# A language-model tower on one core: GpSimd's order of stages changed, its sixteen indirect DMAs of a turn at other places

## The chip, the core and the metric

The kernel runs on one core of one Trainium2 chip. Its engines are TensorE (matmul, PE in the profile), VectorE (DVE), ScalarE (ACT), GpSimd (POOL) and SyncE (SP, which here only issues DMAs). Each engine runs its own instruction stream in order; semaphores order the engines against each other. The metric is the device time of one execution in microseconds, lower is better.

## What is computed

One decoder layer over 32 sequences of 512 tokens, width 256: an embedding with a LoRA part, layer norm, attention in 16 heads of width 16 (a local window of 64 tokens to either side, and a second softmax over the first 64 keys, mixed by a gate), a residual, a second layer norm, and a feed-forward part of 8 experts, of which each token takes two, with a capacity.

```python
orig_out = jnp.take(emb_weight, input, axis=0)
a_rows = jnp.moveaxis(jnp.take(lora_A, input, axis=1), 0, -1)
h = orig_out + jnp.einsum('bsr,dr->bsd', a_rows, lora_B) * SCALING
# attention of _layernorm(h)
scores = jnp.where(local_mask, jnp.einsum('bhqd,bhkd->bhqk', q, k) * scale, -jnp.inf)
attn_local = jnp.einsum('bhqk,bhkd->bhqd', jax.nn.softmax(scores, axis=-1), v)
attn_global = softmax(q . k[:64]) . v[:64]
out = (1.0 - gate) * attn_local + gate * attn_global
h = h + out @ Wout + bout
# experts of x2 = _layernorm(h)
k_probs, k_idx = jax.lax.top_k(jax.nn.softmax(x2 @ router_w.T), 2)   # then a rank in the expert's queue, and a capacity
h = h + x2 + sum of k_probs * (silu(x2 @ w1[e]) @ w2[e])
```

## The kernel before

The program has three parts: a setup, a loop over the 32 sequences (embedding, attention and routing, here called the attention part), and the expert part. The change lies in the attention part alone.

**The attention part is a software pipeline written out by hand.** `ORDER` has one table for each engine. An entry is (flag, stage, argument); the flag says of which sequence, relative to the turn i: old i-3, past i-2, prev i-1, cur i, nxt i+1, far i+2, next i+3. `order(name)` runs the turns and yields an engine's stages in the table's sequence. No scheduler moves anything afterwards: each engine executes exactly its table, and waits where a stage waits on a semaphore. The tables of two engines need not be in step: GpSimd's last third of turn i (from select 0 of nxt on) runs in the first half of TensorE's turn i+1.

**A sequence's attention** goes by quarters g = 0 to 3 of four heads. A quarter has five score tiles, numbered 5g to 5g+4, four local and one global. For each tile TensorE computes `max` (scores in one layout, L670 to L692), VectorE reduces it to row maxima (L951, L955) and cuts them into bf16 terms (L966 to L974), TensorE turns them round (`m_rows`, L778) and computes `exp` (the scores transposed, less the maxima, L712 and L719); ScalarE exponentiates (L864, L868) into the tile `pl`. GpSimd's `sel` (select) then zeroes what lies outside the window with two affine selects (L541, L543), and TensorE multiplies by the values (`out`, L740 for local tiles, L745 for global ones). Out group 3g waits for selects 5g and 5g+1, group 3g+1 for 5g+2 and 5g+3.

**The mixing** of local and global parts, one of four token blocks q at a time, is the stage `mix`: TensorE transposes (L788) into both banks of `psX`; VectorE takes a reciprocal (`rsum`, L1050), multiplies by the gate (`coef`, L1055) and multiplies the block (L1060), which frees both banks (semaphore `o_read`); GpSimd adds the two halves (L574). VectorE's table places coef of block 2 behind max 17 and, behind it, two short operations (`gate2`, L1099, and a routing step, L1005) ahead of L1060. TensorE's m_rows 2 stands behind mix 2 and max 18 in its table and takes a bank of `psX` that mix 2 used, so it waits for L1060 of block 2.

**GpSimd's stages in a turn**: sixteen selects; four `qk3` (L581, a bf16 remainder of q and k, waiting for ScalarE's qk2); four `hold` (L587); four `residual` (L591); four `mix` adds; and sixteen indirect DMAs: eight `gather` (L555 LoRA rows, L558 embedding rows, two for each token block, for sequence i+3) and eight `scatter` (L565, a slot-table entry of 128 tokens each, for a sequence whose routing VectorE has finished). An indirect DMA occupies GpSimd while it is issued; the transfer then runs in a queue of its own.

Lines that wait on these stages:

```python
pool.wait_ge(exp_done, JOBS * s + arg + 1)                      # sel, for ScalarE
pe.wait_ge(sel_done, SELECTS * s + 4 * g + 2 * (k + 1))         # out, for sel
pe.wait_ge(rows_in, GATHERS * (s + 1))                          # embed, for the eight gathers
need(dve, entry_out, GATHERS * s)                               # rank 4, for the scatters of the sequence before
need(dve, attn_done, QB * s + q - 1)                            # L1060, for GpSimd's mix two blocks back
sp.wait_ge(made, 4 * s + 2 * (part + 1))                        # qk_write, for qk1, qk2, qk3
```

Of the kernel before, what the change touches and what calls it, by code (L numbers as in the profile page):

```python
# [89 lines left out]
def build(nc, x, emb, lora_a, lora_b, wqkv, bqkv, wout, bout, wg, bg, rw, w1, w2, y):  # L90
# [20 lines left out]
    with outer:  # L111
# [226 lines left out]
        with ExitStack() as mem:  # L338
# [23 lines left out]
            qk3 = tmp("qk3", [P, 4, T], BF16)  # L362
# [11 lines left out]
            mix = tmp("mix", [P, 2, 2, H, HD])  # L374
# [118 lines left out]
                ("past", "rank", 2), ("prev", "router", None), ("nxt", "max", 8), ("far", "stats1", 1), ("nxt", "max", 9),  # L493
            )
            ORDER["pool"] = (
                ("cur", "sel", 8), ("nxt", "hold", 1), ("nxt", "hold", 2), ("nxt", "hold", 3), ("cur", "sel", 10), ("cur", "sel", 11),
                ("old", "scatter", 4), ("cur", "sel", 12), ("cur", "sel", 13), ("next", "gather", 0), ("next", "gather", 1),
                ("next", "gather", 2), ("old", "scatter", 5), ("old", "scatter", 6), ("old", "scatter", 7), ("cur", "sel", 15),
                ("prev", "residual", 0), ("cur", "sel", 16), ("cur", "sel", 17), ("next", "gather", 3), ("prev", "residual", 1),
                ("cur", "sel", 18), ("prev", "residual", 2), ("prev", "residual", 3), ("nxt", "sel", 0), ("far", "qk3", 0),  # L500
                ("far", "qk3", 1), ("past", "scatter", 0), ("far", "qk3", 2), ("far", "qk3", 3), ("nxt", "sel", 1), ("nxt", "sel", 2),
                ("nxt", "sel", 3), ("next", "gather", 4), ("cur", "mix", 0), ("cur", "mix", 1), ("next", "gather", 5), ("nxt", "sel", 5),
                ("nxt", "sel", 6), ("cur", "mix", 2), ("next", "gather", 6), ("next", "gather", 7), ("cur", "mix", 3), ("nxt", "sel", 7),
                ("past", "scatter", 1), ("far", "hold", 0), ("past", "scatter", 2), ("past", "scatter", 3),
            )
            ORDER["sp"] = (
                ("nxt", "load", 1), ("cur", "m_in", 3), ("nxt", "hold", None), ("nxt", "load", 2), ("nxt", "m_out", 0),
# [1112 lines left out]
```

## Time and profile before

| | us |
|---|---|
| median of 3 runs | 3931.46 (3919.7 to 3950.34) |
| the profiled execution's own time | 3929.91 |
| its span | 3928.1 |
| TensorE busy | 3515.9 |
| GpSimd busy | 2305.2 |
| VectorE busy | 2296.0 |
| ScalarE busy | 1989.1 |

The span runs from the first to the last instruction on the core; the time of the same execution is 1.8 us longer. TensorE's busy time counts the matmuls with modelled ends; the granted clock is given as a share of full speed (1.00 is 2.4 GHz, 0.50 is 1.2 GHz), so 0.76 over a stretch means that part of it ran at the lower level. A row of a timeline has its start, its length, the engine, the line and the operation, and in brackets how long the engine was idle before it and what ended that. A wait row has the waiting line, who was waited for, the total, the number of waits and the longest.

### The profile page before, as it was taken

How to read it: one execution, taken by the hardware profiler on the slowest of the kernel's cores; microseconds unless marked ns; L12 is line 12 of the kernel's file. 1: busy time of each engine (PE TensorE's matmuls, PEld its weight loads, DVE VectorE, ACT ScalarE, POOL GpSimd, SP SyncE). 2: the span in 40 equal slices, each digit the busy share in tenths (PEclk: the TensorE clock that was granted, in tenths of full speed). 3: DMA queues.
4: the chain of work that ended last, by engine and by line, in shares of the span. 5: the costliest groups of instructions: out<-in, count | busy, mean ns of one | idle time of the engine just before them, and what ended most of it. 6: DMA issues, size and time to landing. Idle time of an engine off the chain costs nothing. (4 is left out here: it accounts for less than half of the span.)

```text
span 3928.1 us, 119187 instructions
## 1 busy us (share of the span) xinstructions
PE 3515.9 (90%) x47729; PEld 2848.6 (73%) x47730; DVE 2296.0 (58%) x5585; ACT 1989.1 (51%) x3119; POOL 2305.2 (59%) x2659
## 2 busy tenths in 40 slices
PE   2799888989899898989899849999999998999998
PEld 1466555656565665656566539999999998999998
DVE  4577777787877777677777534343434344343333
ACT  0466665666666565656556524444434444444343
POOL 2466776777776777677676645444444444444444
PEclk8799999999999998899989969999999999999999
DMA  4444544444454454444445323232323233222222
GB/s 107 148 150 129 145 133 142 134 145 140 144 141 143 126 144 138 123 144 133 143 135 145 80 82 59 46 69 47 70 46 67 46 69 66 48 49 47 44 44 40
DMA packets 240810, 397.78 MB, mean 101 GB/s; under 512 B 34692, under 2 KB 148820, under 8 KB 240244
## 3 DMA queue, kind: packets, MB, share of 16 engines
q1 hardware_dynamic: 167908, 299.07, 25.6%
q0 software_dynamic: 70512, 91.16, 13.6%
q8 instruction: 323, 5.29, 0.6%
q10 hardware_dynamic: 1952, 1.31, 0.2%
q14 instruction: 115, 0.94, 0.1%
HBM read 198.55 MB, written 192.88 MB: 100 GB/s over the span
## 5 line engine op out<-in xcount | busy, mean ns | idle before, releaser
L1332 POOL DMA_INDIRECT out_y<-out_t,tok_out x264 | 424.9, 1610 | 763.4 <-DMA out_y<-out_t,tok_out 409.9
L1478 ACT ACTIVATE act<-psS 128x512 f32<-128x512 f32 x528 | 316.0, 599 | 906.5 <-PE psS L1406 905.7
L1540 DVE TENSOR_TENSOR h_lo<-act,h_hi 128x512 fp32r<-128x512 f32 x528 | 367.2, 695 | 584.3 <-ACT h_hi L1479 584.3
L864 ACT ACTIVATE pl<-psS 128x896 f32<-128x896 f32 x512 | 468.4, 915 | 291.5 <-PE psS L712 285.1
L1441 PE MATMUL psO<-w_hi,h_hi 128*128 128x256 f32 x2112 | 598.6, 283 | 0.0
L1441 PE MATMUL psO<-w_lo,h_hi 128*128 128x256 f32 x2112 | 588.9, 279 | 0.0
L1441 PE MATMUL psO<-w_hi,h_lo 128*128 128x256 f32 x2112 | 587.7, 278 | 0.0
L541 POOL TENSOR_SCALAR_AFFINE_SELECT pl<-pl 128x512 f32<-128x512 f32 x512 | 334.4, 653 | 385.7 <-ACT pl L864 384.4
L1406 PE MATMUL psS<-xg_hi,w_hi 128*128 128x256 f32 x1984 | 551.8, 278 | 0.0
L1406 PE MATMUL psS<-xg_hi,w_lo 128*128 128x256 f32 x1984 | 551.5, 278 | 0.0
L1406 PE MATMUL psS<-xg_lo,w_hi 128*128 128x256 f32 x1984 | 551.4, 278 | 0.0
L951 DVE TENSOR_REDUCE negm<-psS 128x4 f32<-128x640 f32 x512 | 416.6, 814 | 206.1 <-PE psS L686 198.4
L1441 PEld LDWEIGHTS psO<-w_hi,h_hi 128*128 128x128 f32 x2112 | 397.1, 188 | 0.0
L1441 PEld LDWEIGHTS psO<-w_lo,h_hi 128*128 128x128 f32 x2112 | 397.1, 188 | 0.0
L1441 PEld LDWEIGHTS psO<-w_hi,h_lo 128*128 128x128 f32 x2112 | 395.5, 187 | 0.0
L1406 PEld LDWEIGHTS psS<-xg_hi,w_hi 128*128 128x128 f32 x1984 | 375.0, 189 | 0.0
L1406 PEld LDWEIGHTS psS<-xg_lo,w_hi 128*128 128x128 f32 x1984 | 372.6, 188 | 0.0
L1406 PEld LDWEIGHTS psS<-xg_hi,w_lo 128*128 128x128 f32 x1984 | 372.4, 188 | 0.0
L1572 DVE TENSOR_SCALAR out_t<-psO,wt_all 128x256 f32<-128x256 f32 x264 | 127.8, 484 | 358.3 <-PE psO L1441 357.0
L543 POOL TENSOR_SCALAR_AFFINE_SELECT pl<-pl 128x512 f32<-128x512 f32 x512 | 326.1, 637 | 0.0
L1479 ACT ACTIVATE h_hi<-psS 128x512 fp32r<-128x512 f32 x528 | 313.1, 593 | 0.0
L1297 POOL DMA_INDIRECT xg<-x_rows,tok_in x245 | 259.0, 1057 | 74.8 <-issue 73.9
(230 smaller groups left out, 7918.0 us busy)
## 6 DMA issues: line engine op xcount, KB each, us to landing
qk_scr<-qk SPq DMA_DIRECT2D x64, 768.0 KB
Q<-qk_scr SPq DMA_DIRECT2D x128, 384.0 KB, 4.6
K<-qk_scr SPq DMA_DIRECT2D x128, 384.0 KB, 5.6
qk_scr<-qk SPq DMA_DIRECT2D x64, 512.0 KB
qk_scr<-qk SPq DMA_DIRECT2D x64, 256.0 KB
h_rows<-held SPq DMA_DIRECT2D x32, 512.0 KB
hb<-h_rows SPq DMA_DIRECT2D x32, 512.0 KB, 5.3
out_y<-h SPq DMA_DIRECT2D x32, 512.0 KB
```

The costliest lines, as they stand in the source:

```text
L541: pool.affine_select(out=cols[:, :, 0:P], in_=cols[:, :, 0:P], compare_op=ALU.is_ge, fill=0.0, base=0, pattern=[[0, 4], [1, P]], channel_m ...
L543: pool.affine_select(out=cols[:, :, P:WIN], in_=cols[:, :, P:WIN], compare_op=ALU.is_ge, fill=0.0, base=0, pattern=[[0, 4], [-1, P]], chan ...
L864: act.activation(pl[:, v, half, :, lo:hi], psS[:, 0:2, lo:hi], ACT.Exp, scale=SCALE).then_inc(exp_done, 1)
L951: dve.tensor_reduce(negm[:, g, 0, v, :, 2 * half:2 * half + 2], psS[:, 2:4, 0:2 * BAND].rearrange("p a (q u) -> p a q u", u=BAND), AX.X, A ...
L1297: pool.indirect_dma_start(out=rows[:, s, :], out_offset=None, in_=x2_rows[:, :], in_offset=bass.IndirectOffsetOnAxis(ap=tokens[:, s:s + 1] ...
L1332: pool.indirect_dma_start(out=y[:, :], in_=out_t[:, tile.out, s, :], in_offset=None, out_offset=bass.IndirectOffsetOnAxis(ap=tok_out[:, ti ...
L1406: last = pe.matmul(psS[:, f // 2, (f % 2) * 256:(f % 2) * 256 + cols], w[:, tile.par, k, fs], x[:, k, 0:cols], start=(k == 0 and n == 0), ...
L1441: last = pe.matmul(psO[:, s, 0:D], h_[:, f, ts], w[:, tile.par, f, :], start=(f == 0 and n == 0), stop=(f == FT - 1 and n == 2))
L1478: act.activation(act32[:, b, :, 0:cols], src, ACT.Silu)
L1479: act.activation(h_hi[:, 2 * b:2 * b + 2, 0:cols], src, ACT.Silu).then_inc(silu_done, 1)
L1540: dve.tensor_tensor(h_lo[:, 2 * b:2 * b + 2, 0:cols], act32[:, b, :, 0:cols], h_hi[:, 2 * b:2 * b + 2, 0:cols].bitcast(F32), ALU.subtract) ...
L1572: dve.tensor_scalar(out_t[:, tile.out, s, :], psO[:, s, 0:D], wt_all[:, bass.ds(tile.h0 + s, 1)], None, ALU.mult).then_inc(out_done, 1)
```

## The change

Only the table `ORDER["pool"]` is written anew. It holds the same 48 entries with other places; the only flag that changes is that scatter 3 of a sequence is executed one turn later (an entry of past becomes one of old). Every stage keeps its instructions and its waits, and the tables of the other engines are the same.

```diff
--- before.py
+++ after.py
@@ -493,15 +493,16 @@
                 ("past", "rank", 2), ("prev", "router", None), ("nxt", "max", 8), ("far", "stats1", 1), ("nxt", "max", 9),
             )
             ORDER["pool"] = (
-                ("cur", "sel", 8), ("nxt", "hold", 1), ("nxt", "hold", 2), ("nxt", "hold", 3), ("cur", "sel", 10), ("cur", "sel", 11),
-                ("old", "scatter", 4), ("cur", "sel", 12), ("cur", "sel", 13), ("next", "gather", 0), ("next", "gather", 1),
-                ("next", "gather", 2), ("old", "scatter", 5), ("old", "scatter", 6), ("old", "scatter", 7), ("cur", "sel", 15),
-                ("prev", "residual", 0), ("cur", "sel", 16), ("cur", "sel", 17), ("next", "gather", 3), ("prev", "residual", 1),
-                ("cur", "sel", 18), ("prev", "residual", 2), ("prev", "residual", 3), ("nxt", "sel", 0), ("far", "qk3", 0),
-                ("far", "qk3", 1), ("past", "scatter", 0), ("far", "qk3", 2), ("far", "qk3", 3), ("nxt", "sel", 1), ("nxt", "sel", 2),
-                ("nxt", "sel", 3), ("next", "gather", 4), ("cur", "mix", 0), ("cur", "mix", 1), ("next", "gather", 5), ("nxt", "sel", 5),
-                ("nxt", "sel", 6), ("cur", "mix", 2), ("next", "gather", 6), ("next", "gather", 7), ("cur", "mix", 3), ("nxt", "sel", 7),
-                ("past", "scatter", 1), ("far", "hold", 0), ("past", "scatter", 2), ("past", "scatter", 3),
+                ("cur", "sel", 8), ("old", "scatter", 3), ("old", "scatter", 4), ("nxt", "hold", 1), ("old", "scatter", 5),
+                ("old", "scatter", 6), ("nxt", "hold", 2), ("nxt", "hold", 3), ("cur", "sel", 10), ("cur", "sel", 11),
+                ("cur", "sel", 12), ("cur", "sel", 13), ("cur", "sel", 15), ("prev", "residual", 0), ("cur", "sel", 16),
+                ("cur", "sel", 17), ("prev", "residual", 1), ("old", "scatter", 7), ("next", "gather", 0), ("next", "gather", 1),
+                ("cur", "sel", 18), ("next", "gather", 2), ("prev", "residual", 2), ("prev", "residual", 3), ("next", "gather", 3),
+                ("next", "gather", 4), ("nxt", "sel", 0), ("next", "gather", 5), ("far", "qk3", 0), ("next", "gather", 6),
+                ("far", "qk3", 1), ("next", "gather", 7), ("far", "qk3", 2), ("past", "scatter", 0), ("far", "qk3", 3),
+                ("nxt", "sel", 1), ("nxt", "sel", 2), ("nxt", "sel", 3), ("cur", "mix", 0), ("cur", "mix", 1), ("nxt", "sel", 5),
+                ("nxt", "sel", 6), ("cur", "mix", 2), ("past", "scatter", 1), ("past", "scatter", 2), ("cur", "mix", 3),
+                ("nxt", "sel", 7), ("far", "hold", 0),
             )
             ORDER["sp"] = (
                 ("nxt", "load", 1), ("cur", "m_in", 3), ("nxt", "hold", None), ("nxt", "load", 2), ("nxt", "m_out", 0),
```

The order of GpSimd's instructions shows the two places where most changes. In the rows AFFINE_SELECT are the two instructions of a select, L581 (after: L582) is qk3, the DMAs onto `la` and `emb_t` are gathers, those onto `slot_table` scatters, and `attn<-mix` is the mix. (Lines of the changed kernel from 507 on have a number higher by one.)

GpSimd before, from select 0 through the four qk3 to select 1, in a turn in the middle:

```order
L541 AFFINE_SELECT pl<-pl 128x4x128
L543 AFFINE_SELECT pl<-pl 128x4x128
L581 TENSOR_TENSOR qk<-qk_rest,qk 128x512 x2
L565 DMA slot_table<-entry,slot_i 41984x2
L581 TENSOR_TENSOR qk<-qk_rest,qk 128x512 x2
L541 AFFINE_SELECT pl<-pl 128x4x128
L543 AFFINE_SELECT pl<-pl 128x4x128
```

GpSimd in the changed kernel, from select 0 through the four qk3 to select 1:

```order
L542 AFFINE_SELECT pl<-pl 128x4x128
L544 AFFINE_SELECT pl<-pl 128x4x128
L559 DMA emb_t<-in_L_tok_emb_weight,id_cur 128x256
L582 TENSOR_TENSOR qk<-qk_rest,qk 128x512
L556 DMA la<-lora_rows,id_cur 128x16
L582 TENSOR_TENSOR qk<-qk_rest,qk 128x512
L559 DMA emb_t<-in_L_tok_emb_weight,id_cur 128x256
L582 TENSOR_TENSOR qk<-qk_rest,qk 128x512
L566 DMA slot_table<-entry,slot_i 41984x2
L582 TENSOR_TENSOR qk<-qk_rest,qk 128x512
L542 AFFINE_SELECT pl<-pl 128x4x128
L544 AFFINE_SELECT pl<-pl 128x4x128
```

Three gathers have come between select 0 and select 1, one behind the select and the others among the qk3; the scatter there stays, one qk3 later.

GpSimd before, from behind select 3 through mixes 0 and 1 and selects 5 and 6 to mix 2:

```order
L555 DMA la<-lora_rows,id_cur 128x16
L574 TENSOR_TENSOR attn<-mix 128x256 x2
L558 DMA emb_t<-in_L_tok_emb_weight,id_cur 128x256
L541 AFFINE_SELECT pl<-pl 128x4x128
L543 AFFINE_SELECT pl<-pl 128x4x128
L541 AFFINE_SELECT pl<-pl 128x4x128
L543 AFFINE_SELECT pl<-pl 128x4x128
L574 TENSOR_TENSOR attn<-mix 128x256
```

GpSimd in the changed kernel, the same place and what follows mix 2:

```order
L575 TENSOR_TENSOR attn<-mix 128x256 x2
L542 AFFINE_SELECT pl<-pl 128x4x128
L544 AFFINE_SELECT pl<-pl 128x4x128
L542 AFFINE_SELECT pl<-pl 128x4x128
L544 AFFINE_SELECT pl<-pl 128x4x128
L575 TENSOR_TENSOR attn<-mix 128x256
L566 DMA slot_table<-entry,slot_i 41984x2 x2
```

The two gathers ahead of and behind the mixes 0 and 1 are gone, so that selects 1 to 3, mixes 0 and 1 and selects 5 and 6 stand without a DMA between them; behind mix 2 are now two scatters where two gathers were.

## Rows read from the trace of the kernel before

**Rows 1.** Head of the profile page.

```profile
span 3928.1 us, 119187 instructions
```

**Rows 2.** Stretches: length, busy (instructions) of PE, PEld, DVE, ACT, POOL; clock; DMA.

```profile
257.40:2137.50 1880.10, 1695.28 (x30138) 1122.21 (x30133) 1424.73 (x3724) 1148.79 (x1652) 1353.54 (x1807) 0.94 0.48 139
...
987.50:1052.40 64.90, 57.30 (x1084) 37.67 (x1077) 51.97 (x142) 40.97 (x59) 48.80 (x66) 1.00 0.52 146
1052.40:1119.60 67.20, 60.89 (x1083) 39.97 (x1076) 51.35 (x129) 40.98 (x59) 49.46 (x66) 0.92 0.46 136
```

**Rows 3.** Waits of TensorE from 257 to 2138 us: total, times, longest.

```profile
PE psX L778 <- DVE mix L1060: 73.1, 29, 2.8
PE psS L719 <- ACT pl L864: 42.8, 27, 1.8
...
PE psO L740 <- POOL pl L543: 6.7, 17, 0.8
```

**Rows 4.** Timeline of GpSimd in the turn from 1052.4 us on.

```profile
1060.34 0.73 POOL L541 TENSOR_SCALAR_AFFINE_SELECT pl<-pl 128x512 f32<-128x512 f32 x1 [7.20 <-ACT pl L864]
1061.02 0.63 POOL L543 TENSOR_SCALAR_AFFINE_SELECT pl<-pl 128x512 f32<-128x512 f32 x1
1061.78 2.45 POOL L581 TENSOR_TENSOR qk<-qk_rest,qk 128x512 bf16<-128x512 f32 x2
...
1068.52 0.63 POOL L541 TENSOR_SCALAR_AFFINE_SELECT pl<-pl 128x512 f32<-128x512 f32 x1
...
1071.45 0.64 POOL L543 TENSOR_SCALAR_AFFINE_SELECT pl<-pl 128x512 f32<-128x512 f32 x1
...
1073.25 1.42 POOL L574 TENSOR_TENSOR attn<-mix 128x256 f32<-128x256 f32 x2
1074.83 0.98 POOL L558 DMA_INDIRECT emb_t<-in_L_tok_emb_weight,id_cur  x1 [0.16 <-issue]
1075.83 0.64 POOL L541 TENSOR_SCALAR_AFFINE_SELECT pl<-pl 128x512 f32<-128x512 f32 x1
...
1077.59 0.62 POOL L543 TENSOR_SCALAR_AFFINE_SELECT pl<-pl 128x512 f32<-128x512 f32 x1
...
1101.46 0.64 POOL L541 TENSOR_SCALAR_AFFINE_SELECT pl<-pl 128x512 f32<-128x512 f32 x1 [1.88 <-ACT pl L864]
```

**Rows 5.** Timeline of VectorE, same turn.

```profile
1071.25 0.28 DVE L1055 TENSOR_TENSOR coef<-rsum,gates 128x32 f32<-128x32 f32 x1
...
1072.19 0.67 DVE L1060 TENSOR_TENSOR mix<-psX,coef 128x512 f32<-128x512 f32 x1
...
1075.60 2.67 DVE L1055 TENSOR_TENSOR coef<-rsum,gates 128x32 f32<-128x32 f32 x1
```

**Rows 6.** Timeline of TensorE, same turn: out 0, mix 2, max 18, m_rows 2.

```profile
1071.47 0.96 PE L740 MATMUL psO<-pl,V 128*32 128x192 f32 x16
...
1072.92 1.09 PE L788 MATMUL psX<-ident,o_t 128*128 128x128 f32 x8
...
1076.02 0.28 PE L686 MATMUL psS<-mask,identb 128*32 128x128 bf16 x7
1079.14 0.37 PE L778 MATMUL psX<-identb,m_cut 128*24 128x128 bf16 x2 [2.85 <-DVE mix L1060]
```

**Rows 7.** Timeline of ScalarE, same turn: the exponentials for selects 5 and 6.

```profile
1074.45 0.92 ACT L864 ACTIVATE pl<-psS 128x896 f32<-128x896 f32 x1 [1.85 <-PE psS L712]
1075.92 0.92 ACT L864 ACTIVATE pl<-psS 128x896 f32<-128x896 f32 x1 [0.55 <-PE psS L712]
```

**Rows 8.** Stretches of 14 us, TensorE alone: length, busy (instructions), granted clock, DMA.

```profile
345.00:359.00 14.00, 11.47 (x159) 0.88 0.55 147
1075.40:1089.40 14.00, 10.92 (x155) 0.76 0.40 105
...
1096.40:1110.40 14.00, 12.36 (x287) 0.88 0.37 100
2116.00:2130.00 14.00, 12.24 (x292) 1.00 0.51 98
```

## The prediction

> **What bounds the kernel now.** I first read the page for the span [rows 1], then the busy time by stretch. In the stretch from 257.4 to 2137.5 us the loop is in its steady state: 28 turns in 1880.1 us, 67.1 us each, with TensorE busy 60.55 us of a turn and GpSimd 48.3 (1695.28 and 1353.54 over 28) at a mean granted clock of 0.94 [rows 2]. The change touches only GpSimd's order in this loop; the expert part behind it has code of its own and stays. TensorE is the engine to follow, because it executes its stages in a fixed order and is idle for only some 6.5 us of a turn.
>
> Next I read what TensorE waits for in those 28 turns. The largest entry is L778 (m_rows) behind VectorE's L1060 (mix): 73.1 us, or 2.6 a turn. The second, L719 behind ScalarE, is 42.8 us in 27 waits, 1.6 us each. GpSimd itself appears only with 6.7 us, at L740 (out) behind a select [rows 3]. So GpSimd looks harmless. It is not, and the timeline of one turn shows why. At 1075.60 VectorE starts coef (L1055), a 128x32 operation, and needs 2.67 us for it, where the same line took 0.28 us at 1071.25 [rows 5]. Its end, 1078.27, is 0.06 us behind the end of GpSimd's four back-to-back select instructions, 1075.83 to 1078.21 [rows 4]. VectorE was held off while GpSimd computed, for the whole run. TensorE's part of m_rows 2 needs the mix behind that coef, so it starts 0.87 us after it, at 1079.14; TensorE's last matmul before it (max 18) had ended at 1076.30 [rows 6]. That is the 2.85 us stall.
>
> The stall costs twice. In the 14 us around it the granted clock averages 0.76, that is 6.7 us at the lower level of 1.2 GHz; such a stretch shows 0.76 in 15 of the 28 turns, 0.88 in 11 and 1.00 in two [rows 8], together 138 us, 4.9 a turn. What one such microsecond costs I take from the turns: the turn at 987.5 us, all at 1.00, has TensorE busy 57.30 us; the mean turn has 60.55 at 0.94 [rows 2]. That is 3.25 us for 8.1 us at the lower level ((1 - 0.94) x 67.1 x 2), so 0.40 each; the 4.9 us cost about 2.0 us a turn.
>
> **The change, part by part.** No instruction is added or removed and no wait either: 16 indirect DMAs a turn change their place among GpSimd's other stages. A DMA between two computing stages costs GpSimd 1.16 us: 0.16 ahead of it, 0.98 itself, 0.02 behind [rows 4]. Counted from the order, before and after:
>
> Between select 7 and select 13: four DMAs and four again (scatters 1 to 4; now 3 to 6). Select 13 waited 1.88 us for ScalarE [rows 4], which takes up what is spread differently ahead of it.
>
> Between select 13 and select 18: seven, now three. Select 18 comes earlier, which removes most of the 6.7 us that TensorE waited for selects: 0.2 us a turn gained. Scatter 7 goes out later by some 2 us; VectorE's rank 4, which needs it landed, is a stage of the next turn.
>
> Between select 18 and select 0: none, now three (gathers 2 to 4), 3.7 us. Select 0 waited 7.20 us for ScalarE [rows 4], which hides them; without that cover they would delay it by 3.7 us. The gathers are wanted a turn later.
>
> Between select 0 and select 1: one, now four, among the four qk3 operations. In the traced turn select 0 ends at 1061.65. Four DMAs (4.64) and four qk3 (1.13 from start to start, as 2.45 for two shows, 4.52) put select 1 at 1070.81 instead of 1068.52 [rows 4], 2.3 us later. That is less than the 3.5 us of three more DMAs because waits of qk3 for ScalarE vanish in between. Select 1 takes 1.2 us and is what out 0 on TensorE waits for. Out 0 started at 1071.47 [rows 6], 1.74 us behind the end of select 1, so it now starts 0.57 us late. **A loss of 0.57 us a turn**, and everything behind it on TensorE moves by that, mix 2 (now 1072.92) and max 18 (then ending at 1076.87) too. SyncE's last write of a qk3 and the load behind it come 2.3 us later as well; TensorE first reads that load in max 0, behind project and embed in the same turn, so I cost it at nothing.
>
> Between select 3 and select 5: two, now none; mix 0 and mix 1 follow the selects at once. Six select instructions take 3.54 us (0.59 each, as from 1075.83 to 1077.59 three do in 1.76) and the two mixes 1.42 [rows 4], so they end at 1070.81 + 3.54 + 1.42 = 1075.77. Between mix 2 and mix 3: two and two.
>
> Now the place that decides. ScalarE's exponentials that release selects 5 and 6 end at 1075.37 and 1076.84 [rows 7], 1.47 us apart, and both move by 0.57, to 1075.94 and 1077.41. Before, gather 5 kept GpSimd until 1075.81, so select 5 began late and select 6 could follow without a gap. Now GpSimd is free at 1075.77, select 5 starts at 1075.98 and ends at 1077.2, and select 6 may not start before 1077.43. **Between them is a gap of about 0.2 us in which VectorE's coef gets its turn.** Coef, ready at 1075.6 + 0.57, thus ends at the latest near 1077.3; if VectorE is let in between the two halves of select 5, near 1076.7. With the 0.87 us behind it, m_rows 2 starts between 1077.5 and 1078.2; another short VectorE operation in front of the mix may be caught by select 6 for 0.5 us, so up to 1078.7. Against 1076.87 that leaves a stall of 0.6 to 1.8 us; I take 1.3, nearer to the upper end because coef is late rather than early. **A gain of 1.3 us a turn.**
>
> The clock: how often does it fall behind a stall of 1.3 us? The nearest row is the other stall, 1.6 us at L719. In the 14 us around that one the clock stayed at 1.00 in 10 of 28 turns and showed mostly 0.88 in the others [rows 8]. I take half the turns with 3.4 us, 1.7 a turn instead of 4.9, which at 0.40 is worth **1.3 us a turn** (bounds: 0 if it falls as now, 2.0 if never).
>
> Sum: 0.57 - 1.3 - 1.3 - 0.2 = -2.2 us a turn, 28 turns, -62 us. The profiled execution has 3928.1 us of span and 3929.9 us of time; the median of the three runs is 1.6 us above that, which I leave aside. 3929.9 - 62 = **3868 us**.
>
> **The rivals.**
>
> (1) VectorE gets in after the one GpSimd instruction that is running. For it: coef at 1071.25 was held only 0.1 us within selects. Against it: at 1075.60 it was held through four. Then coef ends near 1076.7, the stall is 0.7 us and the clock no longer falls: 0.57 - 1.9 - 2.0 - 0.2 = -3.5 a turn, 3831 us. The Trainium skill, "SBUF — State Buffer", section "SBUF: two separate sides", says this: the port pair that VectorE and GpSimd share is an exclusive lock, and whoever starts first has it for one whole instruction. The row at 1075.60 does not agree that one instruction is the end of it. Chance 0.15.
>
> (2) The stall shrinks but the clock falls as often as it does around the 1.6 us stall, or m_rows ends at the late bound: 0.57 - 1.0 - 0.6 - 0.2 = -1.2, 3896 us. Chance 0.20.
>
> (3) The gap between selects 5 and 6 does not appear. GpSimd has only 0.2 us to spare before select 5; if it comes later than that by 0.25 us, the two selects touch again and coef waits to 1078.6. Then m_rows starts 0.4 us later than now, with the stall at 2.6 us and the clock as before: +0.4 - 0.2, 3936 us. Chance 0.17.
>
> (4) Slower. Selects 1 to 3 and mixes 0 and 1 are now one unbroken run of eight instructions, 1070.8 to 1075.8, where before gather 4 broke it after six, at 1072.1. VectorE has short operations of its own to do in that time, coef for quarter 1 and the cut of the row maxima, ahead of the mix at 1072.19 [rows 5] that TensorE's mix 2 waits for. If they were held to the run's end, as coef was at 1075.60, mix 2 would start near 1077.5 instead of 1072.92 and m_rows 2 near 1081.5, 2.4 us later than now, with the clock lower in between: about +2.5 us a turn, 4000 us. Against it: in the like run of six they were let in early, coef after 0.28 us. It decides once VectorE loses some 2.8 us more in that run than now. Chance 0.08.
>
> **How the numbers follow.** My forecast has 0.40, the rivals 0.15, 0.20, 0.17 and 0.08. About 1% (39 us) is what a measurement of this kernel can tell from no change: faster is below 3892. The forecast's own range is 3845 to 3890 (stall 0.6 to 1.8 us, clock bounds). Faster: nearly all of the forecast and of rival 1, and a few hundredths of rival 2, 0.58. Same: the rest of 2, rival 3, 0.33. Slower: rival 4 and a remainder, 0.09. The range that leaves out 2 in 10 drops rival 4 and the lower half of rival 1: 3832 to 3938.
>
> **What would show it.** In the changed profile: select 1 about 2.3 us later behind select 0 and out 0 waiting some 0.6 us for it (if not, the lane was laid out wrongly); a gap of GpSimd between selects 5 and 6 and coef of quarter 2 near 1.2 us instead of 2.67 (if it is still above 2, rival 3); the wait of L778 (there L779) for VectorE at half of 73.1 us or less; the granted clock of the 28 turns above 0.94, near 0.96; TensorE's wait for selects at L740 moved from out 10 to out 0. I am wrong if VectorE's short operations under selects 1 to 3 grow by microseconds, or if TensorE stalls at a place that now shows no wait.

## The result and the profile after

The changed kernel takes 4002.47 us (median of ten runs, 3994.67 to 4020.96), the kernel before 3944.14 beside it: ratio 1.0161, 95% interval 1.0138 to 1.0184. It is **slower by 1.6%**, where 3868 us was forecast. The profiled execution takes 3998.37 us. I read its trace in the same order as that of the kernel before: the span, the loop's stretch, TensorE's waits, then one turn.

The head of the page, to be held against [rows 1]:

```profile
span 3996.5 us, 119187 instructions
```

The stretch of the loop (columns as in [rows 2]):

```profile
257.40:2137.50 1880.10, 1674.89 (x29304) 1112.76 (x29293) 1497.15 (x3629) 1114.59 (x1609) 1313.13 (x1761) 0.92 0.46 135
```

TensorE gets through 29304 matmuls in it, where 30138 were 28 turns. So these are 27.2 turns of 69.1 us, 1.9 us longer each; over 28 turns that is 54 of the 68 us that the span grew, and the rest lies outside this stretch. The granted clock fell from 0.94 to 0.92.

TensorE's waits in that stretch (total, times, longest; to be held against [rows 3], whose L778 is L779 here):

```profile
PE psX L789 <- DVE qk_rest L1085: 44.4, 27, 1.6
PE psS L720 <- ACT pl L865: 43.4, 27, 1.8
PE psS L671 <- DVE negm L952: 42.7, 42, 3.3
...
PE psX L796 <- POOL attn L575: 21.5, 27, 2.0
...
PE psX L779 <- DVE mix L1061: 7.1, 27, 0.3
```

The stall that the prediction wanted to halve is gone: 73.1 us became 7.1, from 2.6 to 0.3 a turn, and what is left stands at m_rows 3, a stage of the same line. But two waits for VectorE stand in its place that the kernel before doesn't have. Mix 0 waits for `qk_rest`, the operation that reads out the bank of `psX` that mix 0 takes: 1.63 us a turn (44.4 over 27.2). The `max` tiles wait for row maxima: 1.57, most of it at max 17. GpSimd's mix adds 0.6 (21.5, formerly 4.9). In sum 1.63 + 1.57 + 0.61 - 2.35 at L779 - 0.24 at the selects is +1.2 us a turn. All listed waits together grew by 1.1 (204.2 us over 27.2 turns, formerly 178.5 over 28), and TensorE's busy time, which is where a lower clock shows, by 1.0 (61.5 us a turn, formerly 60.55); gaps too short for the list shrank by 0.2.

Why is VectorE late? Its groups by line tell. Kernel before, then the changed one (busy us, then mean ns of one, then idle time; zgate, coef, the cut of row maxima, a routing step):

```profile
L1055 DVE TENSOR_TENSOR coef<-rsum,gates 128x32 f32<-128x32 f32 x112 | 108.6, 969 | 1.5
...
L1161 DVE CUSTOM_DVE_ANT_0 xn_wg<-xn,wg_b 128x256 f32<-128x256 f32 x112 | 64.5, 593 | 0.0
L966 DVE CAST m_cut<-negm 128x32 bf16<-128x32 f32 x112 | 49.6, 443 | 0.0
...
L1000 DVE TENSOR_TENSOR chosen<-onehot 128x32 bf16<-128x32 f32 x28 | 7.3, 259 | 1.0
```

```profile
L1162 DVE CUSTOM_DVE_ANT_0 xn_wg<-xn,wg_b 128x256 f32<-128x256 f32 x108 | 157.4, 1475 | 0.0
...
L967 DVE CAST m_cut<-negm 128x32 bf16<-128x32 f32 x109 | 129.0, 1183 | 0.0
...
L1001 DVE TENSOR_TENSOR chosen<-onehot 128x32 bf16<-128x32 f32 x27 | 51.1, 1891 | 0.9
...
L1056 DVE TENSOR_TENSOR coef<-rsum,gates 128x32 f32<-128x32 f32 x108 | 25.8, 239 | 1.3
```

Coef, the operation that the prediction looked at, is free (969 to 239 ns). Three others of the same kind, short and between tiles of SBUF, now take 2.5 to 7 times as long. One turn shows where. (An operation's row starts when VectorE comes to it, here called asking; the time for which it is held lies inside its length.) VectorE, then GpSimd, then TensorE (timeline rows as in [rows 4 to 6]):

```profile
1514.95 1.64 DVE L1162 CUSTOM_DVE_ANT_0 xn_wg<-xn,wg_b 128x256 f32<-128x256 f32 x1
...
1516.77 1.89 DVE L1001 TENSOR_TENSOR chosen<-onehot 128x32 bf16<-128x32 f32 x1
...
1518.66 1.39 DVE L1085 SCALAR_TENSOR_TENSOR qk_rest<-psX,bqk,qk 128x512 f32<-128x512 f32 x2
...
1523.37 3.83 DVE L967 CAST m_cut<-negm 128x32 bf16<-128x32 f32 x1
```

```profile
1514.16 0.95 POOL L559 DMA_INDIRECT emb_t<-in_L_tok_emb_weight,id_cur  x1 [0.16 <-issue]
1515.13 1.17 POOL L582 TENSOR_TENSOR qk<-qk_rest,qk 128x512 bf16<-128x512 f32 x1
1516.46 0.96 POOL L556 DMA_INDIRECT la<-lora_rows,id_cur  x1 [0.16 <-issue]
1517.44 1.17 POOL L582 TENSOR_TENSOR qk<-qk_rest,qk 128x512 bf16<-128x512 f32 x1
...
1522.48 1.17 POOL L582 TENSOR_TENSOR qk<-qk_rest,qk 128x512 bf16<-128x512 f32 x1
1523.59 0.65 POOL L542 TENSOR_SCALAR_AFFINE_SELECT pl<-pl 128x512 f32<-128x512 f32 x1
...
1526.53 0.62 POOL L544 TENSOR_SCALAR_AFFINE_SELECT pl<-pl 128x512 f32<-128x512 f32 x1
```

```profile
1517.25 0.64 PE L693 MATMUL psS<-K,Q 96*128 96x64 bf16 x16
1519.54 1.68 PE L789 MATMUL psX<-ident,o_t 128*128 128x128 f32 x8 [1.65 <-DVE qk_rest L1085]
...
1529.18 0.46 PE L671 MATMUL psS<-K,Q 96*32 96x96 bf16 x16 [1.08 <-DVE negm L952]
```

Zgate (L1162) asks at 1514.95, while gather 5 is being issued, and ends at 1516.59, 0.3 us behind the end of qk3 0 (1516.30). The routing step (L1001) asks during gather 6 and ends at 1518.66, just behind qk3 1 (1518.61). Both stand ahead of the last two blocks of `qk_rest` in VectorE's table, so these are late and TensorE waits 1.65 us at mix 0. Then the cut of quarter 2 (L967) asks in qk3 3 and gets in behind the sixth select instruction: 3.83 us, and TensorE waits 1.08 us at max 17. The longest hold of the turn costs TensorE nothing that its waits show: zgate at 1538.07 takes 4.10 us, under mix 3, selects and a hold.

The clock follows. Two stretches of 14 us, TensorE alone (columns as in [rows 8]), behind mix 0 and behind m_rows 2:

```profile
1518.50:1532.50 14.00, 11.27 (x202) 0.76 0.45 159
1531.00:1545.00 14.00, 12.45 (x208) 1.00 0.55 153
```

The stretch at the lower level, which stood behind m_rows 2 in the kernel before [rows 8], now stands behind mix 0 in this turn.

### The profile page after: what moved, and what is told of

Its sections match the earlier page's. It is cut to its first block and busy times, and to the rows that moved or that the text cites. A ratio compares the mean times of both kernels' runs of the same rounds, so it can differ in the third digit from the quotient of the medians.

```text
span 3996.5 us, 119187 instructions
## 1 busy us (share of the span) xinstructions
PE 3547.1 (89%) x47729; PEld 2873.5 (72%) x47730; DVE 2423.8 (61%) x5585; ACT 1985.5 (50%) x3119; POOL 2297.6 (57%) x2659
## 5 line engine op out<-in xcount | busy, mean ns | idle before, releaser
L671 PEld LDWEIGHTS psS<-K,Q 96*32 96x32 bf16 x8192 | 164.1, 102 | 217.2 <-DVE negm L952 145.2
L671 PE MATMUL psS<-K,Q 96*32 96x160 bf16 (+2 forms) x8192 | 259.1, 243 | 65.5 <-DVE negm L952 56.8
```

Source lines behind the costliest of these rows:

```text
L671: pe.matmul(psS[SUB * c:SUB * (c + 1), 2 + a, q % 2 * BAND + lo:q % 2 * BAND + hi], Q[0:ROWS, 4 * g + 2 * v + a, (4 * q + c) * SUB:(4 * q ...
```

## The experiments

Two ideas are set against each other. **Held off** (theory H, the first idea): a short VectorE operation that asks at the wrong moment is held until GpSimd's instruction, or a whole run of them, is done; what the change costs is set by which operation is caught. **Late** (theory L, the second): the DMAs among the qk3 make GpSimd's selects late, as the prediction reckoned. In the second and third group the names are P (the moment of asking decides) and A (VectorE loses as much in any order). All twelve kernels change `ORDER` alone. The kernel before measured 3938.40, 3935.04 and 3936.13 us beside the three groups of four.

**1. The gathers among the qk3, alone.** Kernel before:

```diff
 ("nxt", "sel", 0),
+("next", "gather", 5),
 ("far", "qk3", 0),
+("next", "gather", 6),
 ("far", "qk3", 1), ("past", "scatter", 0),
+("next", "gather", 7),
 ("far", "qk3", 2),
...
-("next", "gather", 5), ("nxt", "sel", 5), ("nxt", "sel", 6), ("cur", "mix", 2), ("next", "gather", 6), ("next", "gather", 7),
+("nxt", "sel", 5), ("nxt", "sel", 6), ("cur", "mix", 2),
```

> The kernel before, with one edit: gathers 5, 6 and 7 go among the four qk3 (5 ahead of qk3 0, 6 ahead of qk3 1, 7 ahead of qk3 2), as in the changed kernel; all else stays. Theory H (held off): a short VectorE operation that arrives in the last part of a DMA on GpSimd is held through the whole compute instruction behind it, so the operations ahead of block 2 and 3 of qk_rest get late and TensorE's mix 0 waits for VectorE. It expects TensorE's wait for qk_rest at mix 0 to be at 30 us or more (in the kernel before none is listed), the wait at m_rows 2 well below 73, and both to cancel about: 3944 us, between 3915 and 3975. Theory L (lateness: the gathers there do no more than put select 1 later) expects no wait at mix 0, a wait of some 0.6 us a turn at out 0, and the gain at m_rows 2 in full: about 3885 us.

Measured 4058.04 us, ratio 1.0303 (1.0270 to 1.0337).

```profile
PE psX L789 <- DVE mix L1061: 98.3, 25, 4.4
PE psX L789 <- DVE qk_rest L1085: 45.2, 27, 1.7
...
PE psX L779 <- DVE mix L1061: 6.9, 26, 0.3
```

The wait for `qk_rest` at mix 0 came (45.2 us) and that at m_rows 2 went (the 6.9 us are at m_rows 3), as the first idea has it. Both ideas missed the time, because there is a third catch: mix 1 waits 98.3 us. VectorE's routing step L1006 asked in qk3 2 and was held through qk3 2, qk3 3 and five select instructions; coef and the multiply stand behind it:

```profile
1275.77 4.60 DVE L1006 TENSOR_TENSOR before<-before,chosen 128x8 bf16<-128x8 bf16 x1
```

**2. The gathers taken out of the qk3.** Changed kernel:

```diff
+("next", "gather", 5), ("next", "gather", 6), ("next", "gather", 7),
 ("nxt", "sel", 0),
-("next", "gather", 5), ("far", "qk3", 0), ("next", "gather", 6), ("far", "qk3", 1), ("next", "gather", 7), ("far", "qk3", 2),
+("far", "qk3", 0), ("far", "qk3", 1), ("far", "qk3", 2),
 ("past", "scatter", 0), ("far", "qk3", 3),
```

> The changed kernel, with one edit: gathers 5, 6 and 7 are put ahead of select 0, where GpSimd waits for ScalarE; scatter 0 stays ahead of qk3 3. Theory H expects the wait of TensorE at mix 0 for qk_rest (44.4 us in the changed kernel) to be below 10, the mean granted clock of the loop to rise from 0.92 to 0.94 or more, and the time to fall from 4002 to about 3905 us (28 turns by 1.6 us of wait, 0.6 us of select 1 and about 1.3 us of clock), between 3870 and 3945; the wait at max 17 stays near 43. Theory L expects what an earlier select 1 gives, 28 times 0.6 us: about 3985 us.

Measured 3980.82 us, ratio 1.0111 (1.0091 to 1.0131). The wait for `qk_rest` at mix 0 is gone altogether, as the first idea expects, but the time fell by 22 us only, about what the second says and outside the first's range. The saving was lost again: the wait at max 17 more than doubled, since the cut asks 0.73 us into qk3 3 and is held in every turn (VectorE, then GpSimd from qk3 3 on, then TensorE's wait):

```profile
1225.97 3.99 DVE L967 CAST m_cut<-negm 128x32 bf16<-128x32 f32 x1
```

```profile
1225.24 1.18 POOL L582 TENSOR_TENSOR qk<-qk_rest,qk 128x512 bf16<-128x512 f32 x1
1226.35 0.65 POOL L542 TENSOR_SCALAR_AFFINE_SELECT pl<-pl 128x512 f32<-128x512 f32 x1
...
1229.28 0.62 POOL L544 TENSOR_SCALAR_AFFINE_SELECT pl<-pl 128x512 f32<-128x512 f32 x1
```

```profile
PE psS L671 <- DVE negm L952: 92.8, 34, 3.3
```

**3. A DMA ahead of the selects.** Changed kernel:

```diff
-("past", "scatter", 0), ("far", "qk3", 3),
+("far", "qk3", 3), ("past", "scatter", 0),
```

> The changed kernel, with one edit: scatter 0 goes from ahead of qk3 3 to behind it, so that a DMA of about 1 us stands between qk3 3 and selects 1 to 3. Theory H expects the cut of quarter 2 (L967, 3.83 us in a turn of the changed kernel, held through qk3 3 and selects 1 to 3) to be let in at the DMA, so TensorE's wait at max 17 for VectorE (42.7 us) falls below 10, while the wait at mix 0 (44.4 us) stays: 4002 less 28 times 1.1 us, about 3970 us, between 3950 and 3990. Theory L, by which GpSimd's stages and not VectorE's are what is late, expects no change, 4002 within 12 us, since select 1 comes at the same time.

Measured 4010.23 us, ratio 1.0176 (1.0149 to 1.0202): no gain, as the second idea expects. The wait at max 17 is 47.0 us instead of below 10. The cut came behind the DMA, 0.23 us into select 1 (1254.45), and was held through the selects alone:

```profile
1254.68 3.38 DVE L967 CAST m_cut<-negm 128x32 bf16<-128x32 f32 x1
```

So a DMA ahead of a run doesn't protect what comes a moment later. The first idea's number for this run was wrong, and its rule (let in at the DMA) too simple.

**4. VectorE's order.** Changed kernel, the table of VectorE:

```diff
-("nxt", "zgate", 1), ("past", "top", 3), ("past", "top", 4), ("nxt", "qk", 2), ("nxt", "qk", 3), ("cur", "max", 14),
+("nxt", "qk", 2), ("nxt", "qk", 3), ("nxt", "zgate", 1), ("past", "top", 3), ("past", "top", 4), ("cur", "max", 14),
```

> The changed kernel, with GpSimd's order left as it is and one edit in VectorE's: the three short operations ahead of qk 2 (zgate 1 and two of the routing) are executed behind qk 3, so that the two blocks of qk_rest that TensorE's mix 0 waits for are ahead of them. Theory H expects the wait at mix 0 (44.4 us) to fall below 12 although select 1 is as late as in the changed kernel, and the time to fall to about 3920 us, between 3880 and 3965; what is moved may be held later on instead, at no great cost. Theory L expects no change from 4002 within 12 us, since GpSimd is as late as before.

Measured 4070.09 us, ratio 1.0338 (1.0317 to 1.0359). With GpSimd's order untouched, the wait for `qk_rest` at mix 0 is gone from the list, so it was VectorE's order behind a held operation that made it. The time is far above both ideas' numbers. What was moved is caught in its new place, and not at no cost: the routing step that is L1001 in the changed kernel is held 1.90 us again, now ahead of the row maxima of max 14, for which TensorE waits 77.6 us. Another routing step that was not moved, L1006 there, is held 3.85 us, and mix 1 waits (lines are two higher here).

```profile
PE psX L791 <- DVE mix L1063: 95.3, 25, 4.1
PE psS L673 <- DVE negm L958: 77.6, 27, 5.6
```

**5. The wanted gain alone.** Kernel before:

```diff
+("next", "gather", 5),
 ("nxt", "sel", 0),
...
-("cur", "mix", 1), ("next", "gather", 5), ("nxt", "sel", 5),
+("cur", "mix", 1), ("nxt", "sel", 5),
```

> The kernel before, with one edit: gather 5, which stood ahead of select 5, goes ahead of select 0, where GpSimd waits 7 us for ScalarE. It isolates the one gain that the prediction counted on. Theory P (the stall at m_rows 2 comes from coef asking in that DMA's tail, and nothing else changes) expects the wait at m_rows 2 (73.1 us before) below 15 and the time at about 3870 us, between 3820 and 3915. Theory A (VectorE loses some 3 us a turn to GpSimd's runs wherever they stand, and only the operation changes that is caught) expects a new wait of TensorE of 40 us or more for VectorE, and 3944 us within 25.

Measured 3884.57 us, ratio 0.9870 (0.9834 to 0.9906): one DMA moved is worth 50 us. The wait at L779 halves, where P expected less than 15 us, and no wait of 40 us appears that the kernel before lacks:

```profile
PE psX L779 <- DVE mix L1061: 33.4, 37, 1.2
```

**6. DMAs between the selects.** Changed kernel:

```diff
+("next", "gather", 5),
 ("nxt", "sel", 0),
-("next", "gather", 5), ("far", "qk3", 0), ("next", "gather", 6), ("far", "qk3", 1), ("next", "gather", 7), ("far", "qk3", 2),
-("past", "scatter", 0), ("far", "qk3", 3), ("nxt", "sel", 1), ("nxt", "sel", 2), ("nxt", "sel", 3),
+("far", "qk3", 0), ("far", "qk3", 1), ("past", "scatter", 0), ("far", "qk3", 2), ("far", "qk3", 3),
+("nxt", "sel", 1), ("next", "gather", 6), ("nxt", "sel", 2), ("next", "gather", 7), ("nxt", "sel", 3),
```

> The changed kernel, with four DMAs moved: gather 5 ahead of select 0, scatter 0 ahead of qk3 2 (as in the kernel before), gather 6 between selects 1 and 2, gather 7 between selects 2 and 3. So no run of computing instructions from qk3 3 to select 3 is longer than two instructions of a select with one ahead of them. Both theories expect the wait at mix 0 (44.4 us in the changed kernel) gone. Theory A expects the wait at max 17 (42.7 us, and 92.8 with the gathers ahead of select 0) below 15, since a held operation is let in at the next DMA, and a time of about 3890 us; select 1 and out 0 come no later, select 3 some 2.3 us later, which out 1 has the room for. Theory P expects the same or worse by what the later select 3 and mixes 0 and 1 cost.

Measured 3926.88 us, ratio 0.9980 (0.9961 to 0.9999). Max 17 no longer waits to speak of (5.5 us at L671), mix 0 neither. But mixes 0 and 1 now stand directly ahead of selects 5 and 6, coef is caught there again (790 ns on the mean), and L779 waits 61.1 us. Theory A's 3890 us missed; the loss wandered on.

**7. The first half of the change alone.** Kernel before from select 0 on, the changed kernel ahead of it:

```diff
-("cur", "sel", 8), ("nxt", "hold", 1), ("nxt", "hold", 2), ("nxt", "hold", 3), ("cur", "sel", 10), ("cur", "sel", 11),
+("cur", "sel", 8), ("old", "scatter", 3), ("old", "scatter", 4), ("nxt", "hold", 1), ("old", "scatter", 5),
+("old", "scatter", 6), ("nxt", "hold", 2), ("nxt", "hold", 3), ("cur", "sel", 10), ("cur", "sel", 11),
...
```

> The first half of the change alone: from select 8 to the residuals GpSimd's order is the changed kernel's (scatters 3 to 6 among the holds, scatter 7 and gathers 0 to 3 behind residual 1), from select 0 on it is that of the kernel before (with gathers 4 to 7 there). The prediction counted 0.2 us a turn of gain for that half: 3938 us. What the changed kernel's trace shows in that half are two small waits of TensorE, at max 11 (0.4 us a turn) and for attn (0.6): 28 times up to 1.0 us with some clock, up to 3985 us. The wait at m_rows 2 stays near 73 us and that at mix 0 stays away, if the half from select 0 on carries the loss; if the first half carries it, the time is near 4002.

Measured 3962.21 us, ratio 1.0067 (1.0038 to 1.0096): a loss of 27 us where the prediction counted a small gain. A new wait stands at max 4:

```profile
PE psS L693 <- DVE negm L952: 37.3, 27, 2.2
```

It is no held operation. Six scatters stand between mix 3 and the last two holds here, four in the changed kernel. So the holds come late, and VectorE's L1124, which overwrites the `h` that they read, waits for GpSimd; the row maxima that max 4 waits for stand behind it (VectorE, then TensorE):

```profile
1254.30 0.69 DVE L1124 SCALAR_TENSOR_TENSOR h<-psX,emb_t 128x512 f32<-128x512 f32 x1 [1.63 <-POOL held L588]
1254.91 0.81 DVE L952 TENSOR_REDUCE negm<-psS 128x4 f32<-128x640 f32 x1
...
1255.84 2.57 DVE L1147 TENSOR_SCALAR x<-h,mv,rstd 128x256 f32<-128x256 f32 x1
```

```profile
1255.78 1.04 PE L693 MATMUL psS<-K,Q 96*128 96x64 bf16 x16 [1.43 <-DVE negm L952]
```

A layer-norm step is held as well (L1147, 2.57 us, where the mean before was 461 ns), but it asks only when max 4 has started. TensorE's listed waits as a whole even shrank, to 5.5 us a turn from 6.4, since that at L720 nearly vanished (3.1 us in all). What grew is its busy time, 62.2 us a turn against 60.55, at a clock of 0.91 instead of 0.94: the loss lies in the clock.

**8. Scatter 0 back by one place.** Kernel of experiment 2:

```diff
-("far", "qk3", 2), ("past", "scatter", 0), ("far", "qk3", 3),
+("past", "scatter", 0), ("far", "qk3", 2), ("far", "qk3", 3),
```

> The kernel that puts gathers 5 to 7 ahead of select 0 (3980.8 us, with TensorE waiting 3.29 us a turn at max 17, 92.8 us in all, since the cut of quarter 2 asks 0.73 us into qk3 3 and is held to the end of select 3), with one further edit: scatter 0 goes back ahead of qk3 2, where it stood in the kernel before. In the kernel before qk3 3 ran 0.75 us earlier, the cut came behind it, in select 2, and was let in after 0.3 us. Theory P (it is the tenths of a microsecond at which an operation asks that decide) expects the wait at max 17 below 15 us and the time at about 3865 us, between 3830 and 3900. Theory A expects a wait of 40 us or more at max 17 or at another place for VectorE, and 3980 us within 30.

Measured 3852.24 us, ratio 0.9777 (0.9735 to 0.9818), 129 us less than experiment 2 by one DMA moved by one place. Qk3 3 is over before the cut comes; the cut asks 0.29 us into an instruction of select 2 and is let in (VectorE, then GpSimd):

```profile
1176.63 0.38 DVE L967 CAST m_cut<-negm 128x32 bf16<-128x32 f32 x1
```

```profile
1174.06 1.16 POOL L582 TENSOR_TENSOR qk<-qk_rest,qk 128x512 bf16<-128x512 f32 x1 [0.15 <-ACT qk L926]
...
1176.34 0.63 POOL L542 TENSOR_SCALAR_AFFINE_SELECT pl<-pl 128x512 f32<-128x512 f32 x1
```

The wait at L671 is 5.0 us and that at L779 7.6; the loop's clock is 0.96. P's waits and time came, A's did not.

**9. Scatters 1 and 2 behind mix 3.** Kernel of experiment 8:

```diff
-("past", "scatter", 1), ("past", "scatter", 2), ("cur", "mix", 3), ("nxt", "sel", 7), ("far", "hold", 0),
+("cur", "mix", 3), ("nxt", "sel", 7), ("past", "scatter", 1), ("far", "hold", 0), ("past", "scatter", 2),
```

> The version of 3852 us (changed kernel with gathers 5 to 7 ahead of select 0 and scatter 0 ahead of qk3 2), with scatters 1 and 2 taken from between mixes 2 and 3 to behind select 7 and hold 0, where they stood in the kernel before. TensorE's wait for GpSimd's mix there is 22.7 us. Theory P: mix 3 follows mix 2 at once, the wait falls to 5 us or less, VectorE's L1162 that was held 4.1 us is asked for in another place; 3852 less 28 times 0.6 us, about 3833 us, between 3805 and 3855, if nothing else is caught; 3880 and more if another operation that TensorE waits for is.

Measured 3888.21 us, ratio 0.9886 (0.9869 to 0.9904): 36 us slower than experiment 8, not 19 faster. The wait for GpSimd's mix fell only to 12.8 us, and max 4 waits 37.7 us. The cause is that of experiment 7: six scatters stand ahead of the last two holds again, and L1124 waits for these 42.8 us in all (42.0 in experiment 7, not listed in the changed kernel or in experiment 8). P allowed for 3880 us and more, but for an operation caught, and this is an ordinary wait.

**10. All four gathers ahead of select 0.** Kernel before:

```diff
+("next", "gather", 4), ("next", "gather", 5), ("next", "gather", 6), ("next", "gather", 7),
 ("nxt", "sel", 0),
...
-("nxt", "sel", 3), ("next", "gather", 4), ("cur", "mix", 0), ("cur", "mix", 1), ("next", "gather", 5), ("nxt", "sel", 5),
-("nxt", "sel", 6), ("cur", "mix", 2), ("next", "gather", 6), ("next", "gather", 7), ("cur", "mix", 3),
+("nxt", "sel", 3), ("cur", "mix", 0), ("cur", "mix", 1), ("nxt", "sel", 5),
+("nxt", "sel", 6), ("cur", "mix", 2), ("cur", "mix", 3),
```

> The kernel before, with gathers 4, 5, 6 and 7 put ahead of select 0 and nothing else: all that the change wants from select 0 on without a DMA among the qk3, and the first half of the turn as it was. The first half of the change alone cost 27 us; the version of 3852 us has that half. Theory P expects the waits at m_rows 2, mix 0 and max 17 all below 15 us and a time between that of 3852 and 27 us less, about 3835 us, between 3805 and 3865. Theory A (a run without a DMA catches something else) expects a wait of 40 us or more and 3900 or more.

Measured **3838.76 us**, ratio 0.9761 (0.9741 to 0.9780), with experiment 12 the fastest here; it beats both kernels. Of TensorE's waits for VectorE the largest are 17.2 us at mix 1, which the kernel before has too (16.5), and 7.9 at L779. That P's 3835 us came so close is in part luck: it took off the 27 us of experiment 7, which experiment 8 does not lose. The clock is at 0.97:

```profile
257.40:2137.50 1880.10, 1723.23 (x31705) 1138.86 (x31707) 1424.04 (x3902) 1206.13 (x1734) 1416.93 (x1894) 0.97 0.49 144
```

**11. Scatter 0 back, the gathers left among the qk3.** Changed kernel:

```diff
-("next", "gather", 7), ("far", "qk3", 2), ("past", "scatter", 0), ("far", "qk3", 3),
+("next", "gather", 7), ("past", "scatter", 0), ("far", "qk3", 2), ("far", "qk3", 3),
```

> The changed kernel with scatter 0 alone put back, ahead of qk3 2; gathers 5, 6 and 7 stay among the qk3. With the gathers ahead of select 0 this step was worth 129 us. Theory S (scatter 0's place is what costs, whatever the gathers do) expects the same here: about 3875 us, with the wait at max 17 below 15. Theory P (the gathers make VectorE 1.6 us late against GpSimd, and what is caught depends on the moment of asking) expects the wait at mix 0 to stay at 44 us, qk3 2, qk3 3 and selects 1 to 3 to follow each other without a break, and a routing step or coef ahead of mix 1 to be held for some 4 us in them, as in the kernel before with these gathers: TensorE waits 60 us or more at mix 1 for VectorE, about 4050 us, between 4010 and 4080.

Measured 4050.37 us, ratio 1.0300 (1.0280 to 1.0321). The step that was worth 129 us without the gathers costs 48 with them, as P had it, down to the operation: L1006 takes 1406 ns on the mean, and mix 1 waits.

```profile
PE psX L789 <- DVE mix L1061: 97.2, 27, 4.3
PE psX L789 <- DVE qk_rest L1085: 44.3, 27, 1.7
```

**12. No DMA at all from select 0 to mix 2.** Kernel of experiment 8:

```diff
+("past", "scatter", 0),
 ("nxt", "sel", 0),
...
-("past", "scatter", 0), ("far", "qk3", 2),
+("far", "qk3", 2),
```

> The version of 3852 us with scatter 0, too, ahead of select 0: no DMA at all from select 0 to mix 2. If DMAs among computing instructions were the trouble, this would be as fast or faster: 3852 us or less. Theory P expects it to hang on where the cut of quarter 2 asks: qk3 3 is then bound by ScalarE's qk2 alone and starts some 0.3 us earlier than in the 3852 version, the cut asks in select 1 or 2. If it asks in the last half of one of their instructions, it is held to the end of select 3 and TensorE waits 1.5 to 3.3 us a turn at max 17, 3920 to 3980 us; if in the first third, as in the 3852 version, the time stays there within 15 us. The second is the likelier.

Measured 3843.95 us, ratio 0.9775 (0.9756 to 0.9795), level with experiment 8. Within 15 us both answers lead to the same number, so this run does not tell them apart; it shows that the DMA is not needed as a break.

Taken together, the mean time of four of VectorE's operations (ns, from the groups by line of the loop) goes with the time of nearly all kernels:

| kernel | us | coef | cut | routing L1001 | routing L1006 |
|---|---|---|---|---|---|
| before | 3935 to 3944 | 969 | 443 | 259 | 163 |
| changed | 4002 | 239 | 1183 | 1891 | 251 |
| 1 gathers among qk3 | 4058 | 191 | 342 | 1710 | 1392 |
| 2 gathers out | 3981 | 194 | 1235 | 192 | 290 |
| 3 DMA ahead of selects | 4010 | 409 | 1083 | 1831 | 268 |
| 4 VectorE's order | 4070 | 187 | 336 | 1685 | 1180 |
| 5 gather 5 alone | 3885 | 509 | 500 | 225 | 396 |
| 6 DMAs between selects | 3927 | 790 | 329 | 226 | 249 |
| 7 first half alone | 3962 | 742 | 235 | 229 | 241 |
| 8 as 2, scatter 0 back | 3852 | 424 | 349 | 224 | 245 |
| 9 as 8, scatters 1 and 2 | 3888 | 425 | 259 | 227 | 245 |
| 10 before, gathers ahead | 3839 | 419 | 450 | 231 | 247 |
| 11 changed, scatter 0 back | 4050 | 193 | 339 | 1828 | 1406 |
| 12 as 8, scatter 0 ahead | 3844 | 410 | 360 | 192 | 247 |

Each kernel above 3930 us has at least one of the four above 900 ns, and not always the same one; the exception is experiment 7, which loses its time otherwise. None below 3930 us has one. The four are among those that TensorE came to wait for; other operations are held in fast kernels too (L995 takes 1134 ns on the mean in experiment 8 and 1133 in experiment 10).

## Why the prediction was wrong

**The step that failed** is the paragraph "Between select 0 and select 1: one, now four, among the four qk3 operations". It costed three gathers among the qk3 by GpSimd's lane alone, as select 1 being 2.3 us late and out 0 losing 0.57 us. That lateness came (select 1 starts 10.90 us behind select 0, 1512.69 to 1523.59, where 8.18 were [rows 4]: 2.7 us), but out 0 never waited for it, since TensorE itself is later by then: it is not in the list of waits. What the gathers did instead lies on VectorE: zgate and the routing step, which asked while a gather was being issued, were held through the qk3 behind it, and mix 0 waits 1.63 us a turn with the clock falling behind it. Experiment 1 puts that wait on these three gathers, experiments 2 and 4 take it away, by GpSimd's order and by VectorE's. The prediction had the rule from coef in [rows 4, 5] and used it at the one place where a stall already stood. It did not go through VectorE's short operations with GpSimd's new lane among the qk3 beside them.

**The second miss** is a neighbour of the first: scatter 0 one place later made qk3 3 late, so that the cut of quarter 2 asks in it. Experiments 2 and 8 give it a price of its own, 129 us once the gathers are out of the way. Rival 4 named the cut, the place (selects 1 to 3), the hold to their end and, with 4000 us, the time. But its run begins at select 1, while the cut was caught in the qk3 ahead, and it put the harm at mix 2. That stall did not come; the cut cost at max 17, 1.57 us a turn with max 11, instead of its 2.5, and the rest came from mix 0, which no rival held. So the agreement of its 4000 us is luck. Its chance of 0.08 was too low: the row against it, coef let in after 0.28 us [rows 5], says nothing of an operation that asks at another moment.

**The step at m_rows 2 had the right sign, but its mechanism was not the one forecast.** The forecast was a stall of 1.3 us, with coef let in between selects 5 and 6. In the changed kernel m_rows 2 doesn't wait at all, and coef is over before select 5 begins. GpSimd stood idle there, waiting 1.76 us for ScalarE (VectorE, GpSimd, then m_rows 2 and m_rows 3 on TensorE, in the turn above):

```profile
1531.86 0.17 DVE L1056 TENSOR_TENSOR coef<-rsum,gates 128x32 f32<-128x32 f32 x1
```

```profile
1532.29 0.64 POOL L542 TENSOR_SCALAR_AFFINE_SELECT pl<-pl 128x512 f32<-128x512 f32 x1 [1.76 <-ACT pl L865]
```

```profile
1532.92 0.38 PE L779 MATMUL psX<-identb,m_cut 128*24 128x128 bf16 x4
...
1537.96 0.38 PE L779 MATMUL psX<-identb,m_cut 128*24 128x128 bf16 x4 [0.26 <-DVE mix L1061]
```

The gap between the two selects came too (0.24 us, ahead of 1533.76), but nothing needed it. In experiment 5, where no other order is changed, the stall is near the forecast, at most 1.16 us a turn (33.4 over 28.8 turns). But coef gets in at the end of select 5's first instruction there (it asks 0.13 us into it and takes 0.55 us), again ahead of the gap. The gain expected from the stall was oversized in the clock's term: experiment 5's turn is 1.8 us shorter (1880.1 over 28.8 is 65.3 us), 1.45 of that is the wait, and TensorE's busy time fell by 0.5 (60.05 us a turn against 60.55), so the clock gave no more than that, not 1.3. Its loop shows 0.94 as before; the stall at L720 (43.5 us) is still there.

**The rest of the sum.** TensorE's wait for selects at L740 went, as forecast (0.2 us). The clock was to rise above 0.94 and fell to 0.92, because the two new stalls stand where the old one went. The first half of the change was costed at nothing but that 0.2; alone it costs 27 us (experiment 7), by late holds and the clock. In the changed kernel itself neither that wait of L1124 nor one at max 4 is listed, so this is not shown to be a part of its loss. **Rival 1**, one instruction and no more, is out as a rule: 3.83 us under seven. The Trainium skill, "SBUF — State Buffer", section "SBUF: two separate sides", says that GpSimd and some forms of VectorE's operations share a port pair under an exclusive lock, which whoever starts first has for a whole instruction. The rows agree that a held operation waits out a GpSimd instruction (L1001 ends 0.05 us behind qk3 1); that it gets in when this one instruction ends, as rival 1 took it, they don't bear out.

The prediction's last paragraph named both signs: short operations under selects 1 to 3 growing by microseconds, and a stall at a place that showed no wait. Both are there; the wait of out 0 that it also named is not.

## What to carry to other kernels

When an engine's order is changed, don't follow its own lane alone: lay the other engine's short operations beside it, and ask of each what would now be running at the moment it asks, and how much stands behind it. A stall that such a hold makes was shortened or cured here by moving the pieces that meet it to a place where GpSimd waits anyway (experiment 5: one DMA, 50 us; experiment 10: four DMAs, 97 us); spreading them among other work gave the hold new victims. Not every new stall is a hold, so follow the waiting row back to what released it: at max 4 in experiment 7 that was an ordinary wait for a late GpSimd stage. And a price found for one move doesn't carry over to another order: scatter 0's place was worth 129 us in one and cost 48 in the other.

## What the runs showed of the hardware

- A held operation can pass through many GpSimd instructions: 3.83, 3.99 and 4.60 us under seven, where the shortest times of these operations are near 0.1.
- When it is let in is not settled. Operations that asked 0.6 us or more into a qk3 were held to near the end of the selects in the rows shown (0.89, 0.73 and 0.62 us in). Of those that asked early some got in at the end of the instruction (the cut in experiment 8, 0.29 us into a select; coef in experiment 5, 0.13 us in), others not (the cut in experiment 3, 0.23 us in; L1006 in experiment 11, 0.32 us into a qk3 and held 4.89 us). What makes the difference stays open.
- Held time costs only where somebody waits for it: in experiment 8 zgate takes 1229 ns on the mean, against 1475 in the changed kernel and 593 before, and it is one of the fastest kernels here.
- An operation that asks while an indirect DMA is being issued may get its turn only behind the compute instruction that follows it (L1001: asked 0.31 us into gather 6, ended behind qk3 1).
